# A slot table for each group of tiles, with steps moved between the engines and dummy transposes added

## The edit

- Each of the 9 groups has a table of slots of its own, and so has each batch.
- The copy of the values V out of PSUM moves from DVE to ACT. It adds no bias: the bias of V is put through Wo once and added to the bias of the output projection (`bo_all`).
- The first norm of batches 1 to 3 moves from DVE to POOL. DVE takes 5 of 16 copies of the transposed probabilities, not 3.
- POOL adds the two halves of the picked features, and DVE reduces half as many.
- The split of the minimum and maximum in three bf16 parts reads the upper halves of float32 words instead of casting. The wait for POOL's scales moves from before the lookup to behind it.
- In the output, DVE makes the rows of pair 1 itself, POOL those of pair 5, ACT the rest, and the factors of the second part come ahead of pairs 1 and 2.
- PE does dummy transposes: 30 at the start (20 before), 12 ahead of the first projection, 2 to 8 ahead of each fill from slot 72 on, 14 and 8 around the last transposes.

```diff
-ROWS_BY_POOL = (3, 6)
-WARM_UP = 20
+ROWS_BY_POOL = (5,)
+ROWS_BY_DVE = (1,)
+WARM_UP = 30
+WARM_BETWEEN = 12
+WARM_LATE = {"o": 8, "yt": 4, "key": 6, "oht": 5, "ga": 2}
+WARM_LAST = (14, 8)
+WARM_FROM = NU + 8
 TURN = 4
 WEIGH = 6
 NS, NT2, NX = 3, 2, 2
 NP = 5
-PREP = {"xt0": -16, "xt1": -16, "q0": -13, "k0": -11, "q1": -9, "k1": -5, "va": -3, "vb": -1}
-SECOND_PREP = {"xt0": -12, "xt1": -12, "q0": -11, "k0": -9, "q1": -7, "k1": -5, "va": -3, "vb": -1}
-FIRST_PREP = {"xt0": -12, "xt1": -11, "q0": -10, "k0": -9, "q1": -8, "k1": 0, "va": 1, "vb": 3}
-PREPS = [FIRST_PREP, SECOND_PREP, PREP, PREP]
-X_STEPS = [(-16, -15, -13), (-15, -14, -13), (-20, -19, -17), (-20, -19, -17)]
-START = {"low_q": -12, "low_k": -12, "low_v": -8, "low_o": 4, "biases": -12, "table": 0, "route_signs": 0,
-         "slope_signs": 1, "route": 1, "high_o": 3}
...
+POSTS = [
+    {"feats": 2, "feats_low": 3, "o": 5, "stats": 6, "residual": 8, "x1_stats": 10, "yn": 11, "yt": 15, "key": 17,
+     "oht": 18, "ga": 20, "picked": 19, "later": 20, "extremes": 21},
...
+    {"feats": 1, "feats_low": 2, "o": 3, "stats": 4, "residual": 6, "x1_stats": 7, "yn": 8, "yt": 9, "key": 11,
+     "oht": 12, "ga": 13, "picked": 13, "later": 15, "extremes": 18},
+    {"feats": 0, "feats_low": 1, "o": 2, "stats": 3, "residual": 6, "x1_stats": 7, "yn": 10, "yt": 12, "key": 14,
+     "oht": 16, "ga": 17, "picked": 17, "later": 17, "extremes": 20},
+    {"feats": 0, "feats_low": 0, "o": 2, "stats": 3, "residual": 5, "x1_stats": 6, "yn": 7, "yt": 8, "key": 11,
+     "oht": 12, "ga": 16, "picked": 14, "later": 17, "extremes": 18},
+    {"feats": 0, "feats_low": 0, "o": 2, "stats": 3, "residual": 5, "x1_stats": 5, "yn": 7, "yt": 7, "key": 8,
+     "oht": 9, "ga": 13, "picked": 12, "later": 12, "extremes": 17},
+    {"feats": 0, "feats_low": 1, "o": 2, "stats": 3, "residual": 4, "x1_stats": 6, "yn": 7, "yt": 10, "key": 11,
+     "oht": 14, "ga": 16, "picked": 15, "later": 15, "extremes": 17},
+]
+PREPS = [
+    {"xt0": -12, "xt1": -11, "q0": -10, "k0": -9, "q1": -8, "k1": 0, "va": 1, "vb": 3},
+    {"xt0": -12, "xt1": -12, "q0": -11, "k0": -9, "q1": -9, "k1": -7, "va": -3, "vb": -1},
+    {"xt0": -16, "xt1": -15, "q0": -14, "k0": -11, "q1": -9, "k1": -5, "va": -3, "vb": -1},
+    {"xt0": -16, "xt1": -16, "q0": -14, "k0": -11, "q1": -9, "k1": -5, "va": -6, "vb": -1},
+]
+X_STEPS = [
+    [-17, -15, -13],
+    [-15, -14, -13],
+    [-21, -19, -18],
+    [-22, -22, -18],
+]
 RECIP = 2
-POST = {"feats": 2, "feats_low": 3, "o": 4, "stats": 6, "residual": 8, "x1_stats": 9, "yn": 11, "yt": 14, "key": 16,
-        "oht": 18, "ga": 20, "picked": 19, "later": 21, "extremes": 21}
-LATE_POST = {"feats": 1, "feats_low": 2, "o": 3, "stats": 4, "residual": 6, "x1_stats": 7, "yn": 8, "yt": 9, "key": 11,
-             "oht": 12, "ga": 13, "picked": 13, "later": 14, "extremes": 14}
-LAST_POST = {"feats": 1, "feats_low": 1, "o": 2, "stats": 3, "residual": 4, "x1_stats": 5, "yn": 6, "yt": 7, "key": 8,
-             "oht": 9, "ga": 10, "picked": 10, "later": 11, "extremes": 11}
+BIAS_AT = 10
+START = {"low_q": -13, "low_k": -13, "low_v": -9, "low_o": 6, "biases": -13, "table": 0, "route_signs": -1,
+         "slope_signs": -1, "route": 1, "high_o": 3}
...
-    at = base_slot(j) + (POST if j < N_GROUPS - 5 else LATE_POST if j < N_GROUPS - 4 else LAST_POST)[name]
+    at = base_slot(j) + POSTS[j][name]
...
+    fills += [(BIAS_AT, "bo", 0)]
...
-    return g % 16 in (3, 7, 11)
+    return g % 16 in (1, 2, 7, 9, 11)
...
-        tmm_rest = sb("tmm_rest", [NTILE, 2])
-        tmm_b = sb("tmm_b", [NTILE, 3, 2], BF16)
+        tmm = sb("tmm", [NTILE, 3, 2])
+        tmm_b = tmm[:].rearrange("q k e -> q (k e)").bitcast(BF16).rearrange("q (s w) -> q s w", w=2)[:, :, 1]
...
-            sp.dma_start(bv_rows[:], bv.unsqueeze(0).broadcast_to([P, F])).then_inc(bv_loaded, 16)
...
+                sp.dma_start(bv_col[:], bv.rearrange("(c p) -> p c", p=P)).then_inc(bv_loaded, 16)
...
+            def x_norm_by_pool(b, i):
+                if i == 0:
+                    pool.wait_ge(xnT_ready, 2 * b)
+                    pool.wait_ge(x_rstd, b + 1)
+                for t in (2 * i, 2 * i + 1):
+                    ins = pool.tensor_scalar(xn[:, t, :], x_in[:, T * b + t, :], mvx[:, t, 0:1],
+                                             rx[:, t:t + 1], ALU.subtract, ALU.mult)
+                ins.then_inc(xn_ready, 1)
...
-                    chain(pool.tensor_scalar(nm1[:, r], mv1[:, r, 0], -1.0, None, ALU.mult))
...
+                if last_group == N_GROUPS - 1:
+                    few = slice(NT - LAST_FEW, NT)
+                    pool.tensor_scalar(nm1[:, few], mv1[:, few, 0], -1.0, None, ALU.mult)
...
-                ins.then_inc(picked, 1)
+                if size == 1:
+                    ins.then_inc(picked, 1)
+                    return
+                chain(ins)
+                both = pick[:, j % 2, :, :].rearrange("p t (n j) -> p t n j", j=DS)
+                pool.tensor_tensor(both[:, :, 0:NTILE // 2, :], both[:, :, 0:NTILE // 2, :], both[:, :, NTILE // 2:, :],
+                                   ALU.add).then_inc(picked, 1)
...
+                        pool.wait_ge(bv_loaded, 16)
+                        pool.tensor_copy(bv_wide[:], bv_col[:].unsqueeze(2).broadcast_to([P, KC, P])
+                                         ).then_inc(bv_wide_ready, 1)
...
+                    elif name.startswith("x_norm") and i > 0:
+                        x_norm_by_pool(i, int(name[-1]))
...
+            def values(name, t0):
+                def step(b):
+                    ps = await_fill(name, b)
+                    act.copy(V[:, b % 2, t0:t0 + 2, :].rearrange("p t f -> p (t f)"), ps[:]).then_inc(v_ready, 1)
+                return step
...
-                    ins = act.activation(signT[:, c, 0:size * P], ps[:, c * GT * P:c * GT * P + size * P],
-                                         ACT.Sign, bias=gbT[:, 1, c:c + 1], scale=gbT[:, 0, c:c + 1])
-                ins.then_inc(sign_ready, 1)
+                    act.activation(signT[:, c, 0:size * P], ps[:, c * GT * P:c * GT * P + size * P],
+                                         ACT.Sign, bias=gbT[:, 1, c:c + 1],
+                                         scale=gbT[:, 0, c:c + 1]).then_inc(sign_ready, 1)
...
+                if b > 0:
+                    return
...
-            def values(name, t0):
-                def step(b):
-                    ps = await_fill(name, b)
-                    dve.tensor_tensor(V[:, b % 2, t0:t0 + 2, :], ps[:].rearrange("p (t f) -> p t f", t=2),
-                                      bv_rows[:].unsqueeze(1).broadcast_to([P, 2, F]), ALU.add).then_inc(v_ready, 1)
-                return step
+            def bias_rows(_):
+                ps = await_fill("bo", 0)
+                dve.wait_ge(bo_loaded, 16)
+                dve.tensor_tensor(bo_all[:], ps[:, 0:F], bo_rows[:], ALU.add).then_inc(bo_ready, 1)
+                dve.wait_ge(bo_ready, 1)
...
-                                  bo_rows[:].unsqueeze(1).broadcast_to([P, size, F]),
+                                  bo_all[:].unsqueeze(1).broadcast_to([P, size, F]),
...
-                dve.tensor_reduce(nsl[:, n:n + size, :], pick[:, j % 2, 0:size, :].rearrange("p t (n j) -> p t j n", j=DS),
-                                  AX.X, ALU.add).then_inc(nsl_ready, 1)
+                left = F if size == 1 else F // 2
+                dve.tensor_reduce(nsl[:, n:n + size, :],
+                                  pick[:, j % 2, 0:size, 0:left].rearrange("p t (n j) -> p t j n", j=DS), AX.X, ALU.add).then_inc(nsl_ready, 1)
...
-            chain(dve.tensor_reduce(tmm[:], psT[0][0:NTILE, 0:2 * P].rearrange("p (e n) -> p e n", e=2),
+            chain(dve.tensor_reduce(tmm[:, 0, :], psT[0][0:NTILE, 0:2 * P].rearrange("p (e n) -> p e n", e=2),
                                     AX.X, ALU.min))
-            chain(dve.tensor_copy(tmm_b[:, 0, :], tmm[:]))
-            chain(dve.tensor_tensor(tmm_rest[:], tmm[:], tmm_b[:, 0, :], ALU.subtract))
-            chain(dve.tensor_copy(tmm_b[:, 1, :], tmm_rest[:]))
-            dve.tensor_tensor(tmm_b[:, 2, :], tmm_rest[:], tmm_b[:, 1, :], ALU.subtract).then_inc(tmm_ready, 1)
-            dve.wait_ge(scales_ready, N_GROUPS - N_LATE + 1)
+            chain(dve.tensor_tensor(tmm[:, 1, :], tmm[:, 0, :], tmm_b[:, 0:2], ALU.subtract))
+            dve.tensor_tensor(tmm[:, 2, :], tmm[:, 1, :], tmm_b[:, 2:4], ALU.subtract).then_inc(tmm_ready, 1)
             dve.wait_ge(lohi_filled, 1)
...
+            dve.wait_ge(scales_ready, N_GROUPS - N_LATE + 1)
             sum_at = chain.mark(dve.scalar_tensor_tensor(out=sq[:], in0=xs1[:], scalar=2.0, in1=delta[:],
...
-            by_act, by_pool = 0, 0
-            for k, (n0, size) in enumerate(PARTS):
+            def factors(k):
+                n0, size = PARTS[k]
...
-                for i in range(n0 // 2, (n0 + size) // 2):
-                    if i in ROWS_BY_POOL:
```

(99 more changed lines are left out.)

## What the kernel has to compute

```python
x = x + layernorm(attention(layernorm(x)))    # x: 4 x 512 x 256, float32
x = x + layernorm(ffn(layernorm(x)))

def attention(x):                             # 4 heads of 64 features
    q, k, v = (to_heads(t) for t in (x @ Wq + bq, x @ Wk + bk, x @ Wv + bv))
    w = softmax(q @ k.T / 2)                  # 512 x 512 for each batch and head
    return (w @ v) @ Wo + bo

def ffn(x):                                   # every token picks one of 64 tiles of 4 features
    xn = norm(x) * gamma + beta
    s = sign(xn)
    best = argmax(s @ cluster_sigs.T)
    tile = argmax(where(in best cluster, s @ tile_sigs.T, -inf))
    x_slice = xn[the 4 features of tile]
    mn, mx = min and max of x_slice over ALL tokens that picked the same tile
    u = clip((x_slice - mn) / (mx - mn + 1e-8), 0, 1 - 1e-6)
    gi = int(u * 16)
    delta = (bases[tile, j, gi] + slopes[tile, j, gi] * (16 * u - gi)) * output_scale[tile]
    return x + delta placed on the 4 features of tile
```

## Where the time went without the edit

| | |
|---|---|
| time, median of 3 runs | 241.24 us (238.8 to 244.58) |
| the profiled execution: time, span | 240.0 us, 238.2 us |
| PE busy | 178.4 us, 75% |
| DVE busy | 169.3 us, 71% |
| ACT busy | 128.5 us, 54% |
| POOL busy | 74.6 us, 31% |

### Profiler output for the unedited kernel

How to read it: one execution, slowest core, us unless ns; L and a number is a source line. 1 busy time by engine, 2 the same in 40 slices (tenths; PEclk the granted TensorE clock), 3 DMA queues, 4 the chain that set the end, 5 groups by cost and what they waited for, 6 DMA issues and landing times. The chain is left out here.

```text
span 238.2 us, 4434 instructions
## 1 busy us (share of the span) xinstructions
PE 178.4 (75%) x1494; PEld 138.0 (58%) x1494; DVE 169.3 (71%) x464; ACT 128.5 (54%) x299; POOL 74.6 (31%) x186
## 2 busy tenths in 40 slices
PE   3699699999899999799999997987878546230000
PEld 3567477688777888586777885765657424110000
DVE  2628865588667679957779699559957637757755
ACT  2524466756576774848487567865474442200072
POOL 0220200020022016162426146604771234371343
PEclk9979989999999999999999999998899995555555
DMA  5842000000000000000000000000000000000035
GB/s 166 226 135 86 1 0 0 4 0 3 0 0 3 0 3 1 1 4 0 0 3 3 0 3 3 0 3 0 0 3 0 0 0 4 1 1 0 0 132 220
DMA packets 5174, 6.00 MB, mean 25 GB/s; under 512 B 2080, under 2 KB 3488, under 8 KB 5152
## 3 DMA queue, kind: packets, MB, share of 16 engines
q1 hardware_dynamic: 4464, 5.56, 7.2%
q10 hardware_dynamic: 688, 0.17, 0.3%
HBM read 3.63 MB, written 2.10 MB: 24 GB/s over the span
## 5 line engine op out<-in xcount | busy, mean ns | idle before, releaser
L533 ACT ACTIVATE probs<-psS,nmax 128x512 f32<-128x512 f32 x64 | 44.4, 693 | 47.4 <-DVE nmax L661 47.4
L661 DVE TENSOR_REDUCE nmax<-psS 128x1 f32<-128x512 f32 x64 | 43.6, 683 | 21.7 <-PE psS L1053 21.5
L1086 PE MATMUL psV<-probsT,V 128*64 128x128 f32 x512 | 35.7, 282 | 5.2 <-ACT probsT L540 2.2
L1086 PEld LDWEIGHTS psV<-probsT,V 128*64 128x64 f32 x512 | 28.0, 138 | 16.6 <-issue 9.1
L1071 PE MATMUL psT<-cst,probs 128*128 128x128 f32 x256 | 36.9, 282 | 0.0
L540 ACT COPY probsT<-psT 128x512 f32<-128x512 f32 x52 | 30.6, 588 | 11.0 <-PE psT L1071 9.9
L1071 PEld LDWEIGHTS psT<-cst,probs 128*128 128x128 f32 x256 | 29.1, 144 | 3.6 <-issue 3.5
L416 POOL COPY rwide<-rrec 128x256 f32<-128x256 f32 x16 | 7.4, 462 | 63.3 <-DVE rrec L672 63.3
L1053 PE MATMUL psS<-k_lo,q_hi 64*128 64x512 f32 x64 | 16.1, 496 | 0.5 <-DVE k_lo L646 0.5
L406 POOL TENSOR_TENSOR pick<-yn,onehot 128x256 f32<-128x256 f32 x16 | 10.5, 670 | 18.1 <-DVE onehot L744 14.8
L591 ACT ACTIVATE rows_b<-x,c 128x256 f32<-128x256 f32 x12 | 6.1, 588 | 16.5 <-DVE c L920 16.5
(11 more groups left out here) (167 smaller groups left out, 430.6 us busy)
## 6 DMA issues: line engine op xcount, KB each, us to landing
out_dram<-rows_b SPq DMA_DIRECT2D x8, 256.0 KB, 2.1
x_in<-in_L_attn_x SPq DMA_DIRECT2D x3, 512.0 KB, 3.5
x_in<-in_L_attn_x SPq DMA_DIRECT2D x2, 256.0 KB, 3.5
wq<-in_L_attn_Wq SPq DMA_DIRECT2D x1, 256.0 KB, 5.2
wk<-in_L_attn_Wk SPq DMA_DIRECT2D x1, 256.0 KB, 6.0
wv<-in_L_attn_Wv SPq DMA_DIRECT2D x1, 256.0 KB, 6.2
wo<-in_L_attn_Wo SPq DMA_DIRECT2D x1, 256.0 KB, 5.4
cst<-in_shape_constants ACTq DMA_DIRECT2D x1, 160.0 KB, 3.2
```

Of the source, the lines that this page charges most:

```text
L533: act.activation(probs[:, g % NP, :], psS[g % NS][:], ACT.Exp, bias=nmax[:, g % 8:g % 8 + 1], scale=1.0, accum_out=rsum[:, n % 4, h:h + 1] ...
L661: dve.tensor_reduce(nmax[:, g % 8:g % 8 + 1], psS[g % NS][:], AX.X, ALU.max, negate=True).then_inc(max_ready, 1)
L1086: ins = pe.matmul(psV[DH * i:DH * i + DH, m * P:(m + 1) * P], V[:, b % 2, k, cols], probsT[:, (g + i) % NP, k * P:(k + 1) * P], start=(k = ...
```

## On the chip

The edit saved 3.1% of the run time.

| | before | after |
|---|---|---|
| time, median | 241.24 us (238.8 to 244.58) | 232.93 us (232.25 to 233.32) |
| the profiled execution: time, span | 240.0, 238.2 us | 232.25, 230.4 us |
| PE, DVE, ACT, POOL busy | 178.4, 169.3, 128.5, 74.6 us | 185.8, 165.3, 129.6, 93.5 us |

The ratio is 0.9685, 95% interval 0.9607 to 0.9763. Some executions of the kernel before fall in a slower state, some 2 to 3% longer; ratios leave these out, medians do not. The total is the forecast one. Its parts are not, as the traces show when they are laid side by side by fixed points of the program: the exponential of a slot on ACT (one for each of the 64 slots), the transposes of the minimum and maximum on PE (L1132 before, L1217 after), the first reduction of the lookup on DVE (L848, L900), the end.

A forecast was written before the change was run, and what follows sets the result against it. PE was taken to bound the kernel up to about 160 us. Gains of 1.5 + 1 + 3 + 1.4 + 1.7 less 0.6 for the bias give 8 us, so 233 us from 241.24, range 227 to 239.

The forecast's parts named there:

- the tables and the dummy transposes together: Late, 180 to 206 us: dummies hold PE's clock and separate tables order the last groups' steps; 3 us gained.
- the middle: Up to about 160 us: PE bounds, so some 8 us unloaded from DVE count for only 1.5 us.
- POOL's longer queue: In the slower outcome, more work queued on POOL delays the batches' norms; with outlasting dummies about 6 us beyond lost gains.
- the case in which the kernel gets slower: Dummy transposes fail to hold the clock and outlast the late waits, norms come later; near 244 us, chance 0.05.
- The dummies: Dummy transposes hold full clock: 1 us ahead of the first projection, and late a share of 3 us with the tables.
- The tail: From PE's last matmuls on: 1.4 us for an earlier lookup and shorter split, 1.7 us for an earlier last merge.
- the work taken off DVE: Up to about 160 us: moving work from DVE closes only part of PE's gaps, 1.5 us gained.
- the clock at the start: Early, PE is busy at clock 0.81; dummy transposes ahead of the first projection hold full clock, 1 us gained.
- the matmuls of the projected bias: Two matmuls added on PE for the bias of V put through Wo, under 1 us, counted as 0.6 us lost.
- the late stretch: From 180 to 206 us the last groups run as one chain at clock 0.50; 3 us gained by dummies and tables.

## Review

### Why the total was right and its parts were not

**The main cause is the slot tables of the groups.** The kernel before with the nine tables and nothing else took 230.5 us, 10.7 us less than the 241.2 us beside it (10 us by the ratio). The prediction gave the tables and the dummy transposes together 3 us: the tables "order their steps", those of the last groups, and the dummies fill PE's waits, so that the real matmuls run at full clock. It looked for this gain between 180 and 206 us and did not read the stretch just ahead, where PE already stood idle for over a fifth of the time. Before and after:

```profile
160.00:180.00 20.00, 15.58 (x140) 11.14 (x136) 15.31 (x47) 12.55 (x31) 12.92 (x38) 0.91 0.00 1
...
160.00:180.00 20.00, 17.93 (x174) 13.54 (x173) 17.35 (x44) 12.42 (x32) 12.57 (x34) 1.00 0.01 2
```

PE takes its work in the order of the program: a matmul that needs a result of DVE or ACT too early holds back the scores and transposes of the slots behind it. The old tables put the steps of the last groups mostly one slot apart, closer than the results come. What PE waited for from 140 to 212 us before (line, releaser, us in total, times, longest):

```profile
PE psX L1018 <- ACT signT L510: 5.1, 4, 1.7
PE psX L1029 <- DVE onehot L744: 5.0, 4, 2.2
PE psX L1039 <- ACT onehotT L517: 2.2, 4, 0.7
PE psV L1086 <- DVE featsT L681: 1.9, 1, 1.9
PE psX L1009 <- ACT yn L500: 1.8, 1, 1.8
...
PE psX L960 <- ACT signT L510: 1.0, 1, 1.0
```

And from 147 to 208 us in the changed kernel:

```profile
PE psX L1105 <- DVE onehot L801: 2.2, 3, 1.4
PE psV L1162 <- DVE featsT L738: 1.3, 2, 0.7
PE psX L1084 <- ACT yn L556: 0.9, 1, 0.9
...
PE psX L1029 <- ACT signT L566: 0.7, 1, 0.7
...
PE psX L1096 <- ACT signT L566: 0.4, 2, 0.3
```

The waits for signs and choices fall from 13.3 us (5.1 + 5.0 + 2.2 + 1.0) to 3.3 us (2.2 + 0.7 + 0.4). The stretch from the exponential of slot 44 (of 64) to the last transposes, those of the minimum and maximum, falls by 11.65 us. That the tables do it was shown by putting them in alone (the stretch fell from 82.0 to 71.3 us) and by taking them out alone (it rose from 70.4 to 79.1 us). Part of the fall in the waits comes from dummies standing where PE stood idle: without them the same waits are 5.3 us in the changed kernel, and with the tables alone 5.9 us. So the list of waits alone would overstate it; the two runs do not.

**The wait for the norm on POOL was left out of the sum, and nothing cost more.** The prediction said that DVE is not what the middle waits for, so moving work off it counts for little. That was right, but it asked only what the move takes from DVE and not what it does to the path of the result. The norm of a batch takes 4.9 us on POOL and 1.4 us on DVE, and the next batch's transposes, projections and scores hang on it: PE stood idle for 5.3 us at 27 us, and the granted clock from 20 to 40 us was 0.83, against 0.91 with the norm on DVE. In batch 3 it also delays POOL's pick of the features; DVE, in order, waits 2.15 us for it ahead of the next row maximum, and PE 2.2 us in its turn. With the norm back on DVE the kernel took 225.2 us, 7.8 us less than the change as made; in the traces the three norms account for 3.7, 0.9 and 3.0 us of it, and behind the last of them nothing more is lost or won. POOL's longer queue was named in the prediction, but only as part of the case in which the kernel gets slower. The Trainium skill, in "GPSIMD Engine Reference", section "Engine selection", says that elementwise work on POOL is about 2 times slower for two inputs and roughly at line rate for one. The norm, which has one input, takes 1.225 us on POOL and 0.408 us on DVE for 128x256, 3.0 times as much; the rows of the output, an operation of the same shape, take 0.55 to 0.59 us on POOL in all but the last instruction, nearer to what the section says. For the norm the measurement decides, and the section's advice to use VectorE for elementwise work fits.

**The dummies were credited with up to 4 us and give 1.1 us in the medians (1.8 in the profiled spans), all at the start.** From 200 to 206 us they hold the granted clock at full speed where it falls to 0.50 without them, which is the lower of its two levels, 1.2 GHz. Yet the stretch from slot 44 to the transposes is the same with and without them (70.4 and 70.3 us). PE had only 2.73 of 6 us of work there at the low clock, which speaks for other engines ending last in most steps of the chain; or a real matmul, which now stands behind dummies in PE's order, loses there what it wins by the clock. The two were not separated. The Trainium skill, in "TensorE: Matmul & The Clock Gate", section "Terms", gives the penalty of a throttled time as that time multiplied by the share of the clock lost. By that rule the 11.6 us from 200 us to the lookup would cost 5.8 us, an estimate; the runs show 0.1 us from slot 44 to the lookup. At the start PE has work nearly without a break (7.72 of 8 us): from the first projection to the first scores it takes 4.9 us with the clock held and 6.4 us without. But the changed kernel gets to its first projection 1.5 us later than the kernel before (DVE now splits two of the weights ahead of the first norm, which starts at 9.47 us and not 7.92; this was not tried alone), so there was nothing left of it: its first exponential comes at 20.63 us, before at 20.08.

**The tail was sized well.** Expected were 1.4 us from the last transposes to the lookup (no wait for POOL's scales, two steps fewer) and 1.7 us behind it (rows and factors of the output in another order). In the changed kernel these are 1.69 and 1.81 us; in the kernel before with the tail's changes alone 1.43 and 1.86 us. The lookup was waiting for POOL's scales, as read, and the last merge now ends 17.8 us behind the start of the lookup, not 19.8 us.

**Ahead of slot 44 the sign was wrong.** The prediction had a gain of 1.9 us there: 1.5 us for the work taken off DVE and 1 us for the clock at the start, less 0.6 us for the matmuls of the projected bias. With the norm on DVE slot 44 comes at 129.97 us against 130.14 before, so the values on ACT, the half sums, the other copies and the batches' tables together give nothing that one trace can show there, since two traces of kernels with nothing changed ahead of it differ by 2.7 us at that point; as made, the change loses 7.35 us. That the total of 233 us came out is luck, two errors that cancel: 8.65 us too little for the late stretch (3 against 11.65) and 9.25 us too much ahead of it.

What stays open: with the tables of before, the rest of the change without the norm on POOL gives nothing (240.3 against 241.2 us), while on top of the new tables it gives 5.4 us (225.2 against 230.5). 3.1 us of the latter are the tail's, and so 3.6 us are won in the tail in the former, but there slot 44 comes at 135.9 us, not 130.1. So with the old tables the other moves cost time ahead of slot 44. Which of them needs the new tables was not tried.

### What to carry to other kernels

Where engines run fixed orders, look ahead of the place where the clock falls or the busy share drops: list what the in-order engine waited for, and ask for each wait whether the instruction could stand a slot later. Before moving work to a less busy engine, take its duration there and ask who waits for the result; here a term of 4.9 instead of 1.4 us on the path cost 7.8 us of time. A clock held by dummies is worth only the time that it takes off the chain: here 1.8 us where PE was busy nearly all of the time, and 0.1 us where it was busy for less than half.

### What the runs showed of the hardware

- POOL's two-operation `tensor_scalar` on 128x256 float32 took 1.22 us for the norm (subtract, multiply; 12 instructions, one of them 1.66 us). For the rows of the output (multiply, add) it took 0.59, 0.56, 0.56 and 2.04 us before and 0.58 and 2.04 us after: the last one on POOL is recorded at about 2.04 us in all eight kernels, the others at 0.55 to 0.59 us. DVE takes 0.41 us for either. Why the norm takes twice as long as these, even while DVE stands idle, and why the last one stands out, was not tried.
- The profiled executions of the changed kernels repeat single stretches to 0.2 us (70.29, 70.38 and 70.49 us from slot 44 to the transposes). The three changed kernels with the new tables vary by 0.9 to 1.1 us from run to run, the kernel before with the new tables alone by 0.8 us (230.0 to 230.8, four runs), and the kernel before by 6.7 us (238.8 to 245.5). With the old tables the changed kernel varies by 2.1 us (four runs) or 2.8 us (norm on DVE, ten runs), and the kernel before with the new tail by 6.8 us. So in these runs times scatter with the old tables, and least with the new ones; why, was not tried.
